# Low parts of source numbers as uint8 in eight buffers, in the logit stages of a graph kernel on one Trainium2 core

### What does this kernel compute?

```python
el = jnp.sum(feat * attn_l, axis=-1)
er = jnp.sum(feat * attn_r, axis=-1)
e = jax.nn.leaky_relu(el[src] + er[dst], 0.2)
m = jax.ops.segment_max(e, dst, num_segments=N)
e = jnp.exp(e - m[dst])
s = jax.ops.segment_sum(e, dst, num_segments=N)
a = e / s[dst]
msg = feat[src] * a[:, :, None]
out = jax.ops.segment_sum(msg, dst, num_segments=N)
```

### What was edited?

The low parts are below 250, so they fit a byte. They are now written by DVE as uint8 in `prepare`, sent to DRAM as uint8, loaded as uint8, and compared from uint8; the hots stay bf16. `lows` has eight buffers in place of four, which take the same space as before (8 x 4 x 400 bytes a partition in place of 4 x 4 x 400 x 2). The number and the order of the instructions on every engine stay as they were; the constants of the waits on `lows` follow the number of buffers, and SP's first wait for a free buffer of `lows` comes at group 8 in place of group 4.

```diff
@@ edge_logits
-    UNITS_ALL, AHEAD, LEAD, PICKS, GROUP, LOWS, HIGHS = BLOCKS * RUNS, 6, 4, 8, STRIPES, 4, 5
+    UNITS_ALL, AHEAD, LEAD, PICKS, GROUP, LOWS, HIGHS = BLOCKS * RUNS, 6, 4, 8, STRIPES, 8, 5
...
-        lows = st.sb("lows", [P, LOWS, GROUP, BC], BF16)
+        lows = st.sb("lows", [P, LOWS, GROUP, BC], U8)
@@ prep_lookup
-    low_part = st.sb("low_part", [BLOCKS * RUNS, BC], BF16)
+    low_part = st.sb("low_part", [BLOCKS * RUNS, BC], U8)
@@ build
-        g.low_parts = nc.dram_tensor("low_parts", (BLOCKS * RUNS, BC), BF16, kind="Internal").ap()
+        g.low_parts = nc.dram_tensor("low_parts", (BLOCKS * RUNS, BC), U8, kind="Internal").ap()
```

### What did one profiled run look like?

How to read it: one execution, slowest core, us unless ns; L and a number is a source line. 1 busy time by engine, 2 the same in 40 slices (tenths; PEclk the granted TensorE clock), 3 DMA queues, 4 the chain that set the end, 5 groups by cost and what they waited for, 6 DMA issues and landing times. The chain is left out here.

```text
span 5901.9 us, 68186 instructions
## 1 busy us (share of the span) xinstructions
PE 4011.8 (68%) x18036; PEld 2838.3 (48%) x18037; DVE 2786.7 (47%) x6624; ACT 904.9 (15%) x1972; POOL 1705.2 (29%) x1518
## 2 busy tenths in 40 slices
PE   0581982757417678666998999989953925627549
PEld 0451652434205446433676766767643913425337
DVE  4674756127487775686002011020051236667658
ACT  0200001210000012147002021020131400000012
POOL 2476750147628700100000000000004056757400
PEclk9895995558758888798998999989966968969759
DMA  3264982325619900024542433414312224735300
GB/s 115 87 225 128 368 292 65 99 72 177 212 51 317 289 16 16 4 88 178 166 126 75 132 104 96 132 59 135 96 64 73 67 61 137 223 103 171 107 31 19
DMA packets 476276, 734.29 MB, mean 124 GB/s; under 512 B 67999, under 2 KB 349147, under 8 KB 471574
## 3 DMA queue, kind: packets, MB, share of 16 engines
q1 hardware_dynamic: 339515, 504.54, 26.3%
q0 software_dynamic: 81376, 175.99, 10.3%
q10 hardware_dynamic: 55154, 51.01, 2.5%
HBM read 594.23 MB, written 136.80 MB: 124 GB/s over the span
## 5 line engine op out<-in xcount | busy, mean ns | idle before, releaser
L744 PE MATMUL gin_up_sums<-gin_ring,gin_acc 125*128 125x250 f32 (+1 forms) x4000 | 1069.5, 427 | 23.2 <-ACTq L777 23.2
L744 PEld LDWEIGHTS gin_up_sums<-gin_ring,gin_acc 125*128 125x128 f32 x4000 | 755.7, 189 | 331.4 <-ACTq L777 24.2
L726 DVE BATCH_NORM_STATS2 gin_up_stat<-gin_mlp_z x160 | 77.8, 486 | 1160.5 <-ACT gin_mlp_z L774 1160.5
L2310 POOL IOTA two_seats_pid<- 125x1 f32 x1 | 0.1, 137 | 1617.4 <-ACTq L2307 1617.4
L2907 PE MATMUL edge_sum_part<-edge_ring_rows,edge_sum_hot 128*125 x832 | 237.7, 443 | 106.4 <-DVE edge_sum_hot L1705 106.2
L3033 POOL DMA_INDIRECT edge_ring_rows<-edge_table,src_e x203 | 245.1, 1207 | 167.9 <-POOLq L3023 106.4
L3263 PE MATMUL adj_counts_part<-adj_counts_far,adj_counts_low 128*128 128x325 bf16 x1032 | 210.6, 340 | 101.2 <-DVE adj_counts_far L3244 44.2
L2907 PE MATMUL loops_sum_part<-loops_ring_rows,loops_sum_hot 128*125 x832 | 221.5, 429 | 61.2 <-DVE loops_ring_rows L1304 58.7
L2907 PEld LDWEIGHTS edge_sum_part<-edge_ring_rows,edge_sum_hot 128*125 128x125 f32 x832 | 175.7, 219 | 168.4 <-issue 137.4
L2907 PE MATMUL gat_sum_part<-gat_ring_rows,gat_sum_hot 128*125 x832 | 206.2, 401 | 31.1 <-DVE gat_ring_rows L1304 19.7
L2907 PEld LDWEIGHTS loops_sum_part<-loops_ring_rows,loops_sum_hot 128*125 128x125 f32 x832 | 167.6, 206 | 114.9 <-issue 75.9
(11 more groups left out here) (809 smaller groups left out, 7616.2 us busy)
## 6 DMA issues: line engine op xcount, KB each, us to landing
gin_ring<-gin_adj SPq DMA_DIRECT2D x100, 937.5 KB, 4.8
gin_ring<-gin_adj SPq DMA_DIRECT2D x100, 625.0 KB, 3.9
edge_sum_own<-edge_attr_in SPq DMA_DIRECT2D x97, 512.0 KB, 5.7
gin_adj<-adj_counts_tile SPq DMA_DIRECT2D x25, 1562.5 KB
gat_sum_ef<-edge_attr_t_in SPq DMA_DIRECT2D x128, 256.0 KB
gat_gat_held<-edge_attr_t_in SPq DMA_DIRECT2D x64, 256.0 KB
pre<-gat_gat_held ACTq DMA_DIRECT2D x124, 128.0 KB, 2.6
gat_ring_rows<-pre SPq DMA_DIRECT2D x31, 512.0 KB
```

Of the source, the lines that this page charges most:

```text
L726: v.bn_stats(statf[:, bass.ds(i * 12 + (h * 6 + f * UNITS * 6), 6)], z1f[:, nodes(i, h, f * N)]).then_inc(stats, 1)
L744: mm = pe.matmul(sums[h][k][:, 0:n * P].rearrange("p (t n) -> p t n", n=P), acc[:, t, k * 128:(k + 1) * 128], ring[0:P, q, 0:n, c * P:(c + ...
L2310: pool.iota(pid[:], pattern=[[0, 1]], base=0, channel_multiplier=1, allow_small_or_imprecise_dtypes=True).then_inc(made, 1)
```

### How long did it take before?

| | us |
|---|---|
| the profiled execution, its time | 5903.64 |
| its span, first to last instruction | 5901.9 |
| three runs | 5919.96, 5903.48, 5921.72 |
| their median | 5919.96 |
| mean granted TensorE clock of the profiled execution | 0.831 of full speed |
| busy over the span: PE, PEld, DVE, ACT, POOL | 4011.8, 2838.3, 2786.7, 904.9, 1705.2 |

### Faster or slower?

New time over old: 0.9944, so faster.

The changed kernel takes 5886.3 us (median of 11 runs, 5842.9 to 5896.2) against 5917.6 us (median of 11, 5898.6 to 5921.7): a ratio of 0.9944 [0.9929, 0.9959], some 33 us less (31 between the medians). The forecast was 43 less, 5877, with a range of 5830 to 5940.

The account below looks back on a forecast made before the run. POOL's gathers were taken to bound the three logit stages. Longer gathers 9, places 28 and start 6 sum to 43 us less: 5860.6 from the profiled 5903.64, carried to the median 5877 us, range 5830 to 5940.

Parts of the forecast that it names:

- What ends the stage: Logit stages: POOL's gathers end all three; DVE has 61 us to spare in the first.
- The hots: DVE's comparisons from bytes: two columns a cycle, 0.105 us more each, 0.42 us; hidden under POOL's 51 us.
- TensorE: Products in the logit stages: 5.0 us a group against DVE's 4 x 1.21 or more; near but not ahead.
- The step: POOL beside DVE: longer hots make both fall in step, one gather of 1.04 us per unit of 1.34 us.
- Longer gathers: POOL's gathers beside DVE, time above 0.945 us each: 54.7 us over three stages falls to 45.6, 9 us less.
- Places: POOL's idle time for its eight gather places, freed by writes to `pre`: 38 us falls to 10, 28 less.
- Start: POOL's wait for the first picks, in the first and third stages: 3 us less, twice, 6 us.
- Buffers at nothing: Eight buffers of lows: earlier issue by some three units on SP, costed at nothing by itself.
- three signs of being wrong: Gathers above 1.24 us, waits on places above 8 us a stage, or a stage that ends with DVE.
- The transfer is hidden anyway: Rival: places wait for crowding gathers and writes, not lows; only some 8 us of start remain; 5912 us, chance 0.22.
- The hots shut POOL out: Rival: without the step, gathers meet longer hots by chance, 0.36 us each; 18 us slower, 5938 us, chance 0.20.
- One column a cycle: Rival: hots of 0.62 us, unit of 1.60; if no longer meeting gathers, 19 us less a stage; 5863, chance 0.08.

Follow-up runs that it names:

- e3: Kernel before (bf16), loading only the first four of 32 groups of low parts in each logit stage; 5887.7 us in one run.
- e9: The change with four buffers of lows, and twelve places in place of eight for POOL's gathers; 5858.2 us (median of 4), ratio 0.9905.
- e1: The change with four buffers of lows in place of eight; 5877.1 us in a single run.
- e5: Same kernel as e9, in an earlier single run: the change with four buffers of lows and twelve places; 5864.0 us.
- e2: Kernel before (bf16) with eight buffers of lows in the first logit stage alone; 5904.1 us in a single run.
- e4: The change with four buffers, every row of low parts sent twice as long, so 390.6 KB a group as before; 5918.7 us in a single run.
- e6: The change with four buffers, hots made by scalar_tensor_tensor with a tile of ones as second SBUF input; 5983.3 us in one run.
- e11: The change with four buffers, each hot by tensor_scalar also summing its columns into an unread word; 5879.6 us in one run.

### Why was the prediction right, and where it was off?

- **What ends the stage: right.** POOL's last gather in all three stages, DVE with 61 us to spare before and after.
- **The hots: right.** 415 ns against 316, 99 ns more where 105 were taken; the bounds of no change and 0.62 were not reached. The 99 ns were hidden, as forecast. One premise was wrong: "No row shows a DVE instruction with a byte as input", but the pick of the earlier trace rows reads `highs`, which are bytes. With its second input in PSUM it takes 0.62 us, the upper bound that was used, so the bounds stand.
- **TensorE: a slip without effect.** The prediction sets its 5.0 us a group beside DVE's 4 x 1.21 = 4.84 "or more" and calls it "not ahead", but 5.0 is more. The step made DVE's group 4 x 1.34 = 5.4 us, and DVE has no pause in the change; in e3, with short hots and no waits for `lows`, TensorE is busy for all 154 us from 284 to 438.
- **Longer gathers, 54.7 to 45.6: right at 44.9, in part by luck.** The step is there at 1.34 us with one gather. The estimate of 3 us a stage for DVE's block sums was wrong: with places to spare (e9) they hardly break the step, 12.6 us of contact in the first stage against 12.2 for the bare step. What filled the 3 us are the breaks by late places (e1, with the same buffers and eight places, has 15.4).
- **Places, 38 to 10: the mis-sized term.** They went to 19, so 19 us less in place of 28. The step that failed reads "The landings lie between 5.7 (no `lows` at all) and 11.9; halfway, 8.8, they are in time." e1, with the same bytes and eight places, shows 9.8 in the first stage: of the 11.9 us, halving the bytes takes 2.1, not 3.1. The lower end was too low as well: with no `lows` (e3) gather and write land in 3.5 + 3.2 = 6.7, with the `highs` still under way. And the 0.76 us from a landing to the next gather was left out, so that 10.6 stands against a round of 10.7, and late writes become waits. e3 shows that no `lows` at all gives the term in full, e5 that four more places do.
- **Start, 6: right at 5.** 3.1 us less in the first stage and 1.9 in the third.
- **Buffers at nothing: shown,** by e1 and e2.
- **The sum:** 10 + 19 + 5 = 34 from the views of POOL, 34.5 from the stages, 33 by the ratio, against 43.
- **The signs named ahead:** pairs 1.34 us apart and DVE's wait for `lows` (1.2 us) came as said; the write to `pre`, under 5 us, is not on record for the change and was 4.6 in e1; the gathers' mean in the first stage was 1.047 in the ring and 1.099 behind it, against 1.04 to 1.06; the next stage began at 511.67 against about 508. None of the three signs of being wrong came: no group of gathers had a mean above 1.11 us, the idle time counted as places was at most 7.2 us a stage, and POOL ended the stages.
- **The rivals.** "The transfer is hidden anyway" fell with e4 and e3. "The hots shut POOL out" did not come, since the step held; e3 shows what it describes with short hots: half the pauses on DVE (20 to 22 us a stage against 38 to 43), and 0.26 us a gather. "One column a cycle" assumed that longer hots would no longer meet the gathers; e6 shows the opposite and e11 the condition under which it is true.

Left open: why halving the bytes shortens the landings by so little (2.1 us, where taking `lows` away altogether takes 5.2), and how twelve places with bf16 and four buffers would do; no run shows either.

### What carries over to other kernels?

When two engines hold each other up, ask in what order they meet, not only how long each takes: hots made longer cost the gathers less, because one gather then fits each unit. Where a ring of buffers turns in just the time its transfers take to land, look at the landing times and the time to the next gather beside the round (10.6 against 10.7 us), not at the median alone, and add places; that gave here 23 us more by the ratios, beside the 33 of the change. And of an operation that may take several forms, try the one that leaves the other engine alone, even if it is slower itself.

### What was not expected of the hardware?

A DVE operation of some 0.62 us for 400 columns held POOL's gathers, as the quicker one did, when it had two inputs in SBUF (1.33 us a gather in e6), and not at all with one input and a sum beside (0.945 in e11). The picks, of the same form as e6's hots but with one of their inputs in PSUM, run beside gathers of 0.945 in e11 too. The Trainium skill bears on both ("SBUF — State Buffer", Who interferes with whom): a Vector instruction with two SBUF inputs contends with a GpSimd instruction that reads SBUF, and the form of `tensor_scalar` that also writes its accumulator stays out of the two-port modes. The runs agree (1.33 and 0.945 us); the theory behind e6 had left this condition out.

That one engine waits while the other works says nothing yet of the time: in step it was 0.1 us a gather, out of step 0.26 (e3).
